# A graph network kernel: the slice layer rebuilt, with rows made once on ScalarE, weights stationary in the pooling, and the division on GpSimd

## The chip, the cores and the metric

The kernel runs on one core of a Trainium2 chip, as one program and one launch. The metric is the device time of a run in microseconds (us); less is better.

## The reference, cut to what matters

A table of 3125 nodes with 256 features passes four layers: a two-step SAGE layer over 50,000 edges, a slice layer, a graph attention layer over the same edges, and a router with four experts. Only the slice layer bears on this change. The reference normalizes the layer's x row by row (`_layernorm`), gives it to this function with 8 heads (H) of 64 features (D) and 64 slices to a head (G), and adds the result to x:

```
SCALE = D ** (-0.5)
B, N, _ = x.shape
fx_mid = (x @ W_fx + b_fx).reshape(B, N, H, D).transpose(0, 2, 1, 3)
x_mid = (x @ W_x + b_x).reshape(B, N, H, D).transpose(0, 2, 1, 3)
temp = jnp.clip(temperature, 0.1, 5.0)
slice_weights = jax.nn.softmax((x_mid @ W_slice + b_slice) / temp, axis=-1)
slice_norm = slice_weights.sum(axis=2)
slice_token = jnp.einsum('bhnc,bhng->bhgc', fx_mid, slice_weights)
slice_token = slice_token / (slice_norm[..., None] + 1e-05)
q = slice_token @ W_q
k = slice_token @ W_k
v = slice_token @ W_v
attn = jax.nn.softmax(jnp.einsum('bhgc,bhkc->bhgk', q, k) * SCALE, axis=-1)
out_slice = jnp.einsum('bhgk,bhkc->bhgc', attn, v)
out_x = jnp.einsum('bhgc,bhng->bhnc', out_slice, slice_weights)
out_x = out_x.transpose(0, 2, 1, 3).reshape(B, N, INNER)
return out_x @ W_out + b_out

```

The kernel takes the pooling first: `slice_token` is the weights' sum over the normalized rows, then times W_fx, plus the norm times b_fx.

## The kernel before, in words

Nodes lie in tiles of 128 (one to a partition): `BUCKETS` = 25 tiles hold nodes, and `T` = 26 is that number made even; the 26th is empty. Each stage is a `Block`: the engines run their own programs in it, tied by semaphores, and meet at its end. The order of the work on an engine is the order in which its program is written. `Steps.do` issues an instruction and waits for its end before the next; `Steps.did` issues it alone. All data is float32, and every float32 matmul that isn't a transpose shows as two MATMUL rows in the trace.

`slice_layer` (L1871) runs five stages.

1. `layer_stats` (L601): from the sums that `tile_stats` left in `c.bn`, VectorE makes each node's mean and 1/deviation, with a square root on ScalarE.
2. A block in `slice_layer` (L1889) folds W_slice and the temperature into W_x: 24 small products on TensorE (`wlp`, L1917, and `blp`, L1918), which wait for VectorE's copy `bxw` (L1896), then four VectorE instructions that make `wl` and `bl`.
3. `slice_weights` (L1937), two tiles to a turn. VectorE normalizes a tile into `srows` (`rows`, L1958); TensorE transposes it (L2036), ScalarE copies the transpose out (L2011), and TensorE multiplies it by `wl`, 512 columns wide (L2045). VectorE adds `bl`, takes each head's maximum and subtracts it (`logits`, L1969 to L1971). ScalarE takes the exponential into `sw` (L2016). VectorE sums it per head, inverts the sum and multiplies it by `valid` (L1978 to L1980), normalizes the tile a second time, into `pooling` (L1983), and multiplies the exponentials by the inverse (L1984). TensorE then adds the tile to the pooled sums (L2053): three products with a half of `pooling`, or the ones, as the stationary side and the tile's 512 weights as the moving side. Six products with zeros open the sums (L2057) and six close them (L2069), counted in MATMUL rows; VectorE copies the sums out (L2001).
4. `slice_attention` (L2077): a chain of small products on TensorE and evictions on VectorE, one after the other. The division by norm is done here, with a reciprocal over 64x512 elements (L2108). It ends with `zout` (L2134), the 512x256 matrix of the heads' tokens times W_out.
5. `dense` (L639): for each of 26 tiles VectorE copies the 512 weights (L1925), TensorE transposes them (L684), ScalarE copies the transposes out (L709), TensorE multiplies by `zout` (L692), and VectorE adds b_out, adds x and takes the sums of the next layer (L1929, L1931, L598).

GpSimd and the DMA queues have nothing to do in the layer. SyncE loads its weights while the layer before runs (`slice_in`). The next layer (`gat_layer`) starts with `layer_stats` again.

## Time and profile before

| | |
|---|---|
| median of 3 runs | 3415.67 us (3414.46 to 3416.07) |
| the profiled execution | 3416.62 us, span 3414.8 us |
| busy share of the span | TensorE 76%, VectorE 70%, ScalarE 29%, GpSimd 60% |
| stats and folding (stages 1, 2) | 1417.3 to 1434.3, 17.0 us |
| slice_weights (3) | 1434.3 to 1577.2, 142.9 us |
| slice_attention (4) | 1577.2 to 1606.7, 29.5 us |
| dense (5) | 1606.7 to 1667.1, 60.4 us |
| slice layer in all | 249.8 us, 7.3% of the span |

The stages were cut in the timeline at the first instruction of each block, so a stage holds the barrier at its end. Times in the rows are counted from the span's start. The profiled execution lies within 1 us of the median, and it is the one that all durations come from.

### The profile page before, as it was taken

The page shows a single profiled execution, that of the slowest core. Times are in us where ns is not written, and L with a number is a line of the kernel's source. Part 1 is how long each engine was busy: PE and PEld are TensorE (multiplying, and loading weights), DVE is VectorE, ACT ScalarE, POOL GpSimd, SP SyncE. Part 2 cuts the span into 40 slices and gives each one's busy share as a digit, 9 for nine tenths or more (in the row PEclk, how much of TensorE's full clock was granted, in tenths as well). Part 3 has the DMA queues.
Part 4 walks back from the last instruction along what each step waited for, and adds up shares of the span by engine and source line. Part 5 has one row for each costly group of instructions (what it writes and reads, how often), then busy time and mean ns, then how long its engine had stood idle before and what let it go on. Part 6 is the DMA issues. An engine that isn't in the chain of part 4 may idle for free. (4 is left out here: it accounts for less than half of the span.)

```text
span 3414.8 us, 54938 instructions
## 1 busy us (share of the span) xinstructions
PE 2586.1 (76%) x11359; PEld 1800.8 (53%) x11360; DVE 2393.0 (70%) x8470; ACT 1004.7 (29%) x3054; POOL 2047.2 (60%) x2122
## 2 busy tenths in 40 slices
PE   2976776777777777797867887767788884699997
PEld 1213343334433434544756666655667663677776
DVE  6977666556777776696666666666666666577777
ACT  4970000001333333111344555551111112322233
POOL 0777777773777776000077777736777773376763
PEclk9996878877999998898978888877888886699998
DMA  3003334334333435000134444433433343111122
GB/s 130 2 1 100 105 105 147 107 106 90 106 107 106 106 107 97 20 0 0 40 98 111 112 111 111 112 58 92 107 107 107 107 107 46 40 45 28 26 13 79
DMA packets 125104, 273.37 MB, mean 80 GB/s; under 512 B 41402, under 2 KB 67444, under 8 KB 124404
## 3 DMA queue, kind: packets, MB, share of 16 engines
q0 software_dynamic: 92352, 229.23, 27.4%
q1 hardware_dynamic: 32564, 41.97, 3.6%
q8 instruction: 77, 1.26, 0.2%
q14 instruction: 111, 0.91, 0.1%
HBM read 249.27 MB, written 21.66 MB: 79 GB/s over the span
## 5 line engine op out<-in xcount | busy, mean ns | idle before, releaser
L793 POOL DMA_INDIRECT g<-table_dram,graph_src x832 | 792.6, 953 | 305.9 <-PE sum L883 163.3
L883 PE MATMUL sum<-g,oh 128*128 128x257 f32 x1664 | 647.0, 485 | 321.6 <-DMA g<-table_dram,graph_src 121.2
L1273 PE MATMUL sum<-g,oh 128*128 128x260 f32 (+1 forms) x1664 | 569.2, 502 | 207.1 <-DVE g L1198 105.2
L883 PEld LDWEIGHTS sum<-g,oh 128*128 128x128 f32 x1664 | 300.2, 220 | 608.5 <-issue 313.9
L812 DVE TENSOR_TENSOR acc<-acc,sum 128x257 f32 x832 | 351.4, 422 | 331.1 <-PE sum L883 291.9
L1273 PEld LDWEIGHTS sum<-g,oh 128*128 128x128 f32 x1664 | 393.3, 248 | 324.7 <-DVE g L1198 130.0
L1149 POOL DMA_INDIRECT g<-head_dram,graph_src x416 | 404.1, 971 | 131.3 <-issue 99.0
L1149 POOL DMA_INDIRECT g<-heads_dram,graph_src x416 | 400.6, 963 | 131.5 <-issue 89.6
L1168 DVE TENSOR_TENSOR acc<-acc,sum 128x260 f32 (+1 forms) x832 | 352.5, 424 | 29.1 <-PE sum L1273 8.6
L1316 POOL DMA_INDIRECT g<-router_dram,router_src x280 | 264.8, 946 | 111.8 <-issue 70.1
L914 POOL MEMSET weights<- 128x1664 f32 (+2 forms) x3 | 3.2, 1053 | 474.6 <-ACTq L909 450.1
L1225 ACT ACTIVATE g<-g 128x64 f32<-128x64 f32 x832 | 209.9, 334 | 261.6 <-DVE g L1189 261.4
L1249 PEld LDWEIGHTS look<-edm,ohT 128*128 128x128 f32 x1664 | 252.9, 219 | 34.2 <-issue 14.9
L227 ACT ACTIVATE router_left<-router_where,router_field 128x128 f16<-128x128 f16 x474 | 164.1, 393 | 357.0 <-DVE router_where L211 356.9
L1184 DVE TENSOR_TENSOR weights<-g,look 128x32 f32<-128x32 f32 (+1 forms) x208 | 36.7, 176 | 324.9 <-DMA g<-heads_dram,graph_src 167.5
L803 DVE TENSOR_SCALAR oh<-iota,graph_place 128x128 f32<-128x128 f32 x864 | 258.5, 303 | 0.4 <-PEq L548 0.3
L1214 ACT COPY ohT<-flip 128x512 f32<-128x512 f32 x208 | 119.9, 578 | 471.6 <-PE flip L1239 470.4
L1159 DVE TENSOR_SCALAR oh<-iota,graph_place 128x128 f32<-128x128 f32 x832 | 248.0, 302 | 3.8 <-PEq L968 3.8
L1249 PE MATMUL look<-edm,ohT 128*128 x1664 | 227.6, 262 | 5.4 <-ACT ohT L1214 5.2
L2257 PE MATMUL eprod<-w,hid 128*128 128x256 f32 x800 | 192.5, 390 | 11.3 <-DVE eo L2277 11.3
L2243 PE MATMUL hidp<-table,w 128*128 128x256 f32 (+1 forms) x832 | 192.6, 381 | 0.8 <-PEq L1306 0.8
L555 POOL DMA_INDIRECT spots_dram<-graph_pair,graph_cell x110 | 136.5, 1241 | 81.3 <-issue 81.3
(426 smaller groups left out, 4119.4 us busy)
## 6 DMA issues: line engine op xcount, KB each, us to landing
g<-table_dram,graph_src POOLq DMA_INDIRECT x832, 2.8
table_dram<-table SPq DMA_DIRECT2D x26, 260.0 KB, 2.3
x<-in_x SPq DMA_DIRECT2D x2, 3328.0 KB, 13.4
g<-heads_dram,graph_src POOLq DMA_INDIRECT x416, 2.8
g<-head_dram,graph_src POOLq DMA_INDIRECT x416, 2.8
g<-router_dram,router_src POOLq DMA_INDIRECT x280, 2.3
w<-in_w SPq DMA_DIRECT2D x8, 512.0 KB, 5.1
heads_dram<-table SPq DMA_DIRECT2D x13, 272.0 KB, 2.2
```

What stands on the lines that cost most here:

```text
L793: nc.gpsimd.indirect_dma_start(out=g[:, k % RING, :], out_offset=None, in_=c.dram, in_offset=bass.IndirectOffsetOnAxis(ap=slots.src[:, k:k ...
L803: nv.tensor_scalar(oh[:, u, :], c.iota[:, 0:P], slots.place[:, bass.ds(k, 1)], None, ALU.is_equal).then_inc(c.onehots.sem, 1)
L812: nv.tensor_tensor(at, at, total[:, u % 4, 0:W], ALU.add).then_inc(c.added.sem, 1)
L883: nc.tensor.matmul(total[:, u % 4, 0:W], oh[:, u, :], g[:, u, 0:W], start=True, stop=True).then_inc(c.summed.sem, 1)
L1149: nc.gpsimd.indirect_dma_start(out=g[:, k % RING, :], out_offset=None, in_=dram, in_offset=bass.IndirectOffsetOnAxis(ap=slots.src[:, k:k + ...
L1159: nv.tensor_scalar(oh[:, k % RING, :], c.iota[:, 0:P], slots.place[:, k:k + 1], None, ALU.is_equal).then_inc(c.onehots.sem, 1)
L1168: nv.tensor_tensor(at, at, total[:, k % QUAD, 0:W], ALU.add).then_inc(c.added.sem, 1)
L1225: ins = nc.scalar.activation(g[:, k % RING, h * C:(h + 1) * C], g[:, k % RING, h * C:(h + 1) * C], ACT.Identity, scale=g[:, k % RING, widt ...
L1249: ins = nc.tensor.matmul(look[:, q % banks, u, 0:2 * heads], oht[:, q % 2, u, :], flat(c.edm[:, bass.ds(tiles[u], 1), 0:2 * heads]), start ...
L1273: nc.tensor.matmul(total[:, u, 0:W], oh[:, k % RING, :], g[:, k % RING, 0:W], start=True, stop=True).then_inc(c.summed.sem, 1)
L1316: nc.gpsimd.indirect_dma_start(out=g[:, k % RING, :], out_offset=None, in_=dram, in_offset=bass.IndirectOffsetOnAxis(ap=slots.src[:, k:k + ...
L2243: ins = self.nc.tensor.matmul(self.hidp[:, half % 3, hb % 2, 0:cols], self.w1[:, e % 2, k, hb * P:(hb + 1) * P], self.xt[:, k, pair * 2 * ...
```

## The change

- **Stages 1 and 2** become one block, `slice_begin`. TensorE's 16 `wlp` products wait for the weights alone and go ahead of the 8 `blp` products, which wait for `bxw`. A new row of numbers, `shift` = -mean/deviation, is made for ScalarE.
- **Stage 3**: ScalarE normalizes each tile once, as scale * x + shift, into a ring of six `srows` with a 257th column of ones. Both the transposes and the pooling read it. VectorE keeps add, maximum, subtraction, sum and reciprocal; GpSimd multiplies the exponentials by the inverse sums, in place. The pooling takes four pieces of 128 weights as the stationary side and the row with its ones (257 columns) as the moving side, four products to a tile. The products with zeros go; the sums stay in PSUM. 25 tiles, one to a turn, written out without a loop.
- **New block `slice_means`**: divides the pooled sums by norm + 1e-5 with a per-partition factor, turns them (12 transposes) and copies them out, with a row of shares norm/(norm + 1e-5).
- **Stage 4**: the token comes straight out of TensorE (8 more products add shares * b_fx); five VectorE instructions ahead of q, k, v, the reciprocal among them, become one copy. b_out/8 is added to `zout`.
- **Stage 5**: 25 tiles; TensorE transposes `sw` in place (`given`), VectorE's copy and its add of b_out go.

```
--- before.py
+++ after.py
-def dense(nc, c, halves, width, weights, prep, post, store=None, after=None, keep=None):
+def dense(nc, c, halves, width, weights, prep, post, store=None, after=None, keep=None, given=None, tiles=T):
...
+            if not given:
+                for t in range(4):
+                    prepare(t)
+            for t in range(tiles):
+                if t + 4 < tiles and not given:
                     prepare(t + 4)
                 finish(t)
...
+        def post(v, t, prod):
+            x = c.x[:, t, :]
+            v.do(nc.vector.tensor_tensor(x, x, prod, ALU.add))
+            return tile_stats(nc, c, t)
+
+        dense(nc, c, 4, D, lambda h: zout[:, h, :], None, post, given=lambda t: sw[:, t, :], tiles=BUCKETS)
...
+            def logits(t):
+                u = t % 2
+                dve.wait_ge(c.product.sem, prod_at + t + 1)
+                v.do(nv.tensor_tensor(lg[:, u, :], prod[:, u, :], bl[:, :], ALU.add))
+                v.do(nv.tensor_reduce(mx[:, u, 0, :], by_head(lg[:, u, :]), AX.X, ALU.max))
+                nv.tensor_tensor(by_head(lg[:, u, :]), by_head(lg[:, u, :]), last(mx[:, u, 0, :], G), ALU.subtract).then_inc(c.ready.sem, 1)
+
+            def weights(t):
+                u = t % 2
+                dve.wait_ge(c.expo.sem, expo_at + t + 1)
+                v.do(nv.tensor_reduce(sums[:, u, :], by_head(sw[:, t, :]), AX.X, ALU.add))
+                if t >= 2:
+
+                    dve.wait_ge(c.weighted.sem, weighted_at + t - 1)
...
+                    nv.reciprocal(mx[:, u, 1, :], sums[:, u, :]).then_inc(c.divisor.sem, 1)
...
+            logits(0)
+            for t in range(N):
+                if t + 1 < N:
+                    logits(t + 1)
+                weights(t)
...
+        @block.gpsimd
+        def _(pool):
+            for t in range(N):
+                pool.wait_ge(c.divisor.sem, divisor_at + t + 1)
+                nc.gpsimd.tensor_tensor(by_head(sw[:, t, :]), by_head(sw[:, t, :]), last(mx[:, t % 2, 1, :], G), ALU.mult).then_inc(c.weighted.sem, 1)
...
+            def normal(t):
+
+                if t >= RING_:
+                    act.wait_ge(c.taken.sem, pooled_at + t - RING_ + 1)
+                nc.scalar.activation(rows[:, t % RING_, 0:D], c.x[:, t, :], ACT.Identity, scale=c.stat[:, t, 1:2],
+                                     bias=shift[:, t:t + 1]).then_inc(c.rows_in.sem, 1)
...
+            def pool(t):
+                pe.wait_ge(c.weighted.sem, weighted_at + t + 1)
+                for k in range(4):
+                    ins = nc.tensor.matmul(pooled[:, k, 0:D + 1], sw[:, t, k * P:(k + 1) * P], rows[:, t % RING_, :], start=(t == 0), stop=(t == N - 1))
+                ins.then_inc(c.taken.sem, 1)
+
             turn(0)
             turn(1)
             multiply(0)
...
+            for t in range(N):
+                if t + 2 < N:
+                    turn(t + 2)
+                if t + 1 < N:
+                    multiply(t + 1)
+                if t >= 1:
+                    pool(t - 1)
+            pool(N - 1)
...
+def slice_means(nc, c, pooled, meant, shares):
...
+            v.do(nv.tensor_scalar(total[:, :, 0], pooled[:, :, D], EPS, None, ALU.add))
+            v.do(nv.reciprocal(total[:, :, 1], total[:, :, 0]))
+            v.did(nv.tensor_tensor(means[:, :, D], pooled[:, :, D], total[:, :, 1], ALU.mult))
+            c.inverted = v.at + v.n
+            for b in range(2):
+                v.did(nv.tensor_scalar(means[:, b, 0:D], pooled[:, b, 0:D], total[:, b, 1:2], None, ALU.mult))
+            c.averaged = v.at + v.n
+            dve.wait_ge(c.product.sem, done + 1)
+            v.did(nv.tensor_copy(meant[:, 0, :], turned[:, 0, :]))
+            v.did(nv.tensor_copy(shares[:, :], sharep[:, :]))
...
-                v.did(nv.tensor_tensor(by_head(st), by_head(norm), last(bfx, G), ALU.mult))
-                v.do(nv.tensor_scalar(den, norm, EPS, None, ALU.add))
-                v.do(nv.reciprocal(den, den))
                 dve.wait_ge(c.product.sem, done + 1)
-                v.do(nv.tensor_tensor(st, st, tokp[:, :], ALU.add))
-                v.did(nv.tensor_tensor(st, st, den, ALU.mult))
+                v.did(nv.tensor_copy(st, tokp[:, :]))
...
-                        ins_ = mm(hs(tokp, h), wfx[:, kk, h * G:(h + 1) * G], pooled[:, kk, h * G:(h + 1) * G], kk == 0, kk == 1)
+                        mm(hs(tokp, h), wfx[:, kk, h * G:(h + 1) * G], meant[:, kk, h * G:(h + 1) * G], kk == 0, False)
+                    ins_ = mm(hs(tokp, h), hs(bfx, h), hs(shares, h), False, True)
```

VectorE in the middle of `slice_weights` before, for one tile (`sprod` is TensorE's product, `slog` the logits, `smx` the maxima and sums, `sw` the exponentials):

```order
L1969 TENSOR_TENSOR slog<-sprod,bl 128x512 [waits product]
L1970 TENSOR_REDUCE smx<-slog 128x8 [waits dve_step]
L1971 TENSOR_TENSOR slog<-slog,smx 128x512 [waits dve_step]
L1978 TENSOR_REDUCE smx<-sw 128x8 [waits expo]
L1979 RECIPROCAL smx<-smx 128x8 [waits dve_step]
L1980 TENSOR_SCALAR smx<-smx,valid 128x8 [waits dve_step]
L635 TENSOR_SCALAR pooling<-x,stat 128x256 [waits taken]
L1984 TENSOR_TENSOR sw<-sw,smx 128x512 [waits dve_step]
```

The same place after the change:

```order
L1984 TENSOR_TENSOR slog<-sprod,bl 128x512 [waits product]
L1985 TENSOR_REDUCE smx<-slog 128x8 [waits dve_step]
L1986 TENSOR_TENSOR slog<-slog,smx 128x512 [waits dve_step]
L1991 TENSOR_REDUCE ssums<-sw 128x8 [waits expo]
L2000 RECIPROCAL smx<-ssums 128x8 [waits weighted,dve_step]
```

Five instructions are left of nine (the ninth, `srows`, stands in its own group before), and the reciprocal has a new wait on GpSimd's multiplication of two tiles ago.

TensorE after the change, one tile in the middle of `slice_weights`:

```order
L2051 MATMUL sflip<-ident,srows 128x128 [waits feature_major,rows_in]
L2051 MATMUL sflip<-ident,srows 128x128
L2059 MATMUL sprod<-wl,srowsT 128x512 [waits ready,feature_major]
L2059 MATMUL sprod<-wl,srowsT 128x512
L2065 MATMUL spool<-srows,sw 128x257 [waits weighted]
L2065 MATMUL spool<-srows,sw 128x257 x3
```

The transposes are those of tile t+2, the product that of t+1, the pooling that of t-1; before, it was four transposes, four products of 512 columns and six poolings of 512 columns to a pair, with the poolings waiting for VectorE's L1984. They now wait for GpSimd.

## Rows read from the trace of the kernel before

**Rows 1.** Windows, one to a stage: us, busy us (x instructions), PEclk, DMA share, GB/s.
```profile
1417.30:1434.30 17.00, 10.47 (x48) 10.31 (x48) 5.08 (x16) 0.32 (x1) 0.00 (x0) 0.57 0.00 0
1434.30:1577.20 142.90, 130.83 (x324) 57.43 (x324) 118.17 (x235) 27.16 (x53) 0.00 (x0) 0.97 0.00 0
1577.20:1606.70 29.50, 15.99 (x108) 10.60 (x108) 13.81 (x18) 0.63 (x1) 0.00 (x0) 0.61 0.00 1
1606.70:1667.10 60.40, 58.28 (x312) 51.02 (x312) 42.05 (x104) 15.22 (x26) 0.00 (x0) 0.97 0.00 1
```
**Rows 2.** Timeline of VectorE, one turn of slice_weights: start us, us, instruction.
```profile
1497.11 0.80 DVE L635 TENSOR_SCALAR srows<-x,stat 128x256 f32 x2
1497.82 0.68 DVE L1978 TENSOR_REDUCE smx<-sw 128x8 f32 x1
1498.54 0.20 DVE L1979 RECIPROCAL smx<-smx 128x8 f32<-128x8 f32 x1
...
1502.80 0.69 DVE L1969 TENSOR_TENSOR slog<-sprod,bl 128x512 f32<-128x512 f32 x1
...
1504.85 0.68 DVE L1969 TENSOR_TENSOR slog<-sprod,bl 128x512 f32<-128x512 f32 x1
...
1507.06 0.79 DVE L635 TENSOR_SCALAR srows<-x,stat 128x256 f32 x2
```
**Rows 3.** Timeline of TensorE in the same turn.
```profile
1504.93 1.02 PE L2053 MATMUL spool<-sw,ones 128*128 x2
1505.79 0.60 PE L2036 MATMUL sflip<-ident,srows 128*128 128x128 f32 x4
1506.22 3.60 PE L2045 MATMUL sprod<-wl,srowsT 128*128 128x512 f32 x8
```
**Rows 4.** Lines L1705 and L2456: GpSimd's tensor_tensor; duration ns min/median/max, first and last start.
```profile
L1705 POOL TENSOR_TENSOR folded<-gw,rows x2: 1175/1176/1177, 2259.4 to 2260.6; 128x512 f32<-128x512 f32 x2
L2456 POOL TENSOR_TENSOR x<-x,acc x8: 725/902/907, 3368.9 to 3395.2; 128x256 f32<-128x256 f32 x8
```
**Rows 5.** Lines L2423 and L2277: VectorE beside that GpSimd work.
```profile
L2423 DVE SCALAR_TENSOR_TENSOR x<-acc,gates,x x14: 472/942/947, 3371.4 to 3407.1; 128x256 f32<-128x256 f32 x14
L2277 DVE TENSOR_TENSOR eo<-eprod,rows x6: 406/412/425, 3368.0 to 3392.8; 128x256 f32<-128x256 f32 x6
```
**Rows 6.** ScalarE: line L2484, and a group of slice_weights (busy us, mean ns).
```profile
L2484 ACT ACTIVATE acc<-acc,gates x8: 496/499/502, 3367.7 to 3393.4; 128x256 f32<-128x256 f32 x8
L2011 ACT COPY srowsT<-sflip 128x256 f32<-128x256 f32 x26 | 9.6, 371 | 43.8 <-PE sprod L2045 22.9 <-PE sflip L2036 20.9
```
**Rows 7.** Timeline at the start of slice_weights.
```profile
1441.33 3.60 PE L2045 MATMUL sprod<-wl,srowsT 128*128 128x512 f32 x8
1443.26 0.69 DVE L1969 TENSOR_TENSOR slog<-sprod,bl 128x512 f32<-128x512 f32 x1 [1.28 <-PE sprod L2045]
```
**Rows 8.** Timeline of dense, TensorE, two tiles.
```profile
1619.22 1.89 PE L692 MATMUL prod<-zout,rowsT 128*128 128x256 f32 x8
...
1621.39 0.81 PE L692 MATMUL prod<-zout,rowsT 128*128 128x256 f32 x3
```
**Rows 9.** Timeline of slice_attention.
```profile
1577.54 2.05 PE L2146 MATMUL tokp<-pooled,table 128*64 128x64 f32 x32 [2.12 <-PEq L1951]
...
1578.60 3.34 DVE L2108 RECIPROCAL tok<-tok 64x512 f32<-64x512 f32 x1
...
1583.43 3.57 PE L2146 MATMUL qkvp<-tok,table 64*64 64x512 f32 x4 [3.84 <-DVE tok L2111]
```
**Rows 10.** The layer before's last product (timeline), and windows that bear on TensorE's clock.
```profile
1414.87 1.10 PE L692 MATMUL prod<-sw,rowsT 128*128 128x256 f32 x4 [0.28 <-DVE bn L598]
...
1418.00:1420.00 2.00, 0.00 (x0) 0.00 (x0) 1.17 (x6) 0.32 (x1) 0.00 (x0) 0.93 0.00 0
1420.00:1430.00 10.00, 9.16 (x43) 9.20 (x44) 0.97 (x3) 0.00 (x0) 0.00 (x0) 0.50 0.00 0
1380.00:1400.00 20.00, 17.51 (x81) 12.60 (x79) 19.10 (x54) 4.98 (x14) 0.00 (x0) 1.00 0.01 1
```

More of the change, by code:

```diff
@@ L696, in _ @@
             turn(1)
-            for t in range(T):
-                if t + 2 < T:
+            for t in range(tiles):
+                if t + 2 < tiles:
                     turn(t + 2)
@@ L713, in taken @@
                 after(t).then_inc(c.scaled.sem, 1)
-            for t in range(T):
+            for t in range(tiles):
                 copied(t)
@@ L738, in dense @@
             c.stored.base += 16 * turns
-        for s in (c.rows_in, c.flipped, c.feature_major, c.product, c.taken):
-            s.base += T
+        for s in (c.flipped, c.feature_major, c.product, c.taken):
+            s.base += tiles
+        if not given:
+            c.rows_in.base += tiles
         if after:
@@ L1973, in weights @@
-            def weights(i):
-                for u in range(2):
-                    t = i * 2 + u
-                    sv = flat(sw[:, bass.ds(t, 1), :]).rearrange("p (h g) -> p h g", h=SH)
-                    dve.wait_ge(c.expo.sem, expo_at + i * 2 + u + 1)
-                    v.do(nv.tensor_reduce(mx[:, u, 1, :], sv, AX.X, ALU.add))
-                    v.do(nv.reciprocal(mx[:, u, 1, :], mx[:, u, 1, :]))
-                    v.did(nv.tensor_scalar(mx[:, u, 1, :], mx[:, u, 1, :], c.valid[:, bass.ds(t, 1)], None, ALU.mult))
-                    dve.wait_ge(c.taken.sem, pooled_at + i * 2 + (u - 1))
-                    v.do(normalized(nc, c, b[:, u, :], t))
-                    nv.tensor_tensor(sv, sv, last(mx[:, u, 1, :], G), ALU.mult).then_inc(c.weighted.sem, 1)
@@ L1986, in _ @@
[L1986 to L2001 removed]
+            dve.wait_ge(c.slice_in, 16 * len(SLICE_ROOM))
@@ new lines, in _ @@
+            v.did(nv.tensor_copy(bxw[:, :, :], last(bx, P)))
+            c.wide = v.at + v.n
+            v.did(nv.tensor_tensor(mean, bn[:, :, 1], bn[:, :, 4], ALU.add))
+            v.do(nv.tensor_tensor(rstd, bn[:, :, 1], bn[:, :, 4], ALU.subtract))
+            v.do(nv.tensor_tensor(rstd, rstd, rstd, ALU.mult))
+            v.did(nv.tensor_scalar(mean, mean, 0.5, None, ALU.mult))
+            v.do(nv.tensor_scalar(rstd, rstd, 0.25, None, ALU.mult))
+            v.do(nv.scalar_tensor_tensor(rstd, bn[:, :, 2], 1.0 / D, rstd, ALU.mult, ALU.add))
@@ new lines, in _ @@
+            v.did(nv.scalar_tensor_tensor(rstd, bn[:, :, 5], 1.0 / D, rstd, ALU.mult, ALU.add))
+            c.varied = v.at + v.n
+            v.do(nv.tensor_scalar(invt[:, :], row(c.rows, "temp"), 0.1, 5.0, ALU.max, ALU.min))
+            v.did(nv.reciprocal(invt[:, :], invt[:, :]))
+            dve.wait_ge(c.act_step.sem, c.act_step.base + 1)
+            v.do(nv.reciprocal(rstd, rstd))
+            v.did(nv.scalar_tensor_tensor(shift[:, :], mean, -1.0, rstd, ALU.mult, ALU.mult))
+            dve.wait_ge(c.product.sem, c.product.base + 1)
@@ L2002, in _ @@
+            for k in range(2):
+                v.did(nv.tensor_tensor(by_head(wl[:, k, :]), by_head(wlp[:, k, :]), last(invt[:, :], G), ALU.mult))
+            v.do(nv.tensor_tensor(by_head(bl[:, :]), by_head(blp[:, :]), mid(row(c.rows, "b_slice"), SH), ALU.add))
+            v.did(nv.tensor_tensor(by_head(bl[:, :]), by_head(bl[:, :]), last(invt[:, :], G), ALU.mult))
             v.end()
@@ L2018, in _ @@
[L2018 to L2024 removed]
+            a = Steps(act, c.act_step)
+            act.wait_ge(c.dve_step.sem, c.varied)
+            a.did(nc.scalar.activation(rstd, rstd, ACT.Sqrt, bias=c.eps[:, 0:1]))
+            a.end()
         @block.tensor
         def _(pe):
[L2028 removed]
@@ L2060, in _ @@
             multiply(0)
-            with pe.Fori(0, turns - 2) as i:
-                turn(i + 2)
-                multiply(i + 1)
-                pool(i)
-            multiply(turns - 1)
-            pool(turns - 2)
-            pool(turns - 1)
-            for n in range(3):
-                ins = nc.tensor.matmul(pool_[:, n, :], c.zero[:, :], zero, start=False, stop=True)
-            ins.then_inc(c.taken.sem, 1)
-        for s in (c.rows_in, c.flipped, c.feature_major, c.product, c.ready, c.expo, c.weighted):
-            s.base += T
@@ L2133, in _ @@
                 dve.wait_ge(c.product.sem, done + 6)
-                v.did(nv.tensor_copy(zout[:, :, :], zp[:, :, :]))
+                v.wait()
+                v.did(nv.tensor_tensor(zout[:, :, :], zp[:, :, :], mid(part[:, :], 4), ALU.add))
                 v.end()
```

273 lines of the change are left out of this document (131 added, 142 removed).

## The prediction

> **What bounds the kernel now.** I read the windows of the slice layer's stages first [rows 1]: 17.0 + 142.9 + 29.5 + 60.4 = 249.8 us, one after the other, with a barrier between them and nothing of another layer beside them. Whatever a stage loses comes off the end in full. In slice_weights TensorE is busy 92% and VectorE 83%, so the busy shares name TensorE. The timeline of VectorE says otherwise [rows 2]: one turn (two tiles) takes 1507.06 - 1497.11 = 9.95 us, and in it each instruction starts as the one before ends. TensorE's own work in a turn, from its timeline [rows 3]: two MATMUL rows of 512 columns start 0.86 apart (0.43 each), four transposes take 0.43 (0.107 each). 20 of the first and 4 of the second make 9.0 us. So VectorE's in-order chain sets 4.98 us to a tile, and TensorE stands 0.5 behind it. Dense is bound by TensorE: products of two tiles start 2.17 us apart [rows 8], for 12 rows of 0.214 and 0.107. Attention is a chain of waits in which TensorE's clock is mostly low (0.61) [rows 1].
>
> **slice_weights, per tile.** VectorE loses both normalizations, the multiplication by `valid` and the long multiplication. Add to the next instruction behind the subtraction is 1504.85 - 1502.80 = 2.05; sum and reciprocal are 0.72 + 0.24 [rows 2]. That is 3.0 us. TensorE: transposes 0.215, product 4 x 0.43 = 1.72, pooling 8 rows of 257 columns, 8 x 0.216 = 1.73 by the pace of dense: 3.66 us. ScalarE gains a normalization, 0.50 from the nearest SBUF-to-SBUF row of 256 columns [rows 6], beside a copy (0.37) and an exponential, which together were 27.2/26 = 1.04 [rows 1]: 1.5 us. GpSimd: its tensor_tensor of 128x512 took 1.18, and one of 256 took 0.73 to 0.90 [rows 4]. So 1.18 is the low end; twice the slowed 256-column one, 1.80, is one upper end, and twice 1.18 = 2.35 the farther one, as the broadcast runs along the inner dimension here and nowhere in the trace. I take 1.18: it is the same size, and what slowed the others is not beside it, as shown below.
>
> No engine alone sets the period, a loop of waits does. TensorE finishes the product of tile t+1; VectorE adds 0.22 later (product rows from 1441.33, four of 0.43, add at 1443.26 [rows 7]), and goes add, maximum, subtraction, 2.05, then the sum of tile t, 0.72, and its reciprocal, 0.20. GpSimd follows 0.1 later for 1.18, and 0.2 later TensorE may pool tile t. In TensorE's order stands the product of t+2 ahead of that pooling, and transposes and the product of t+3 behind it. From product t+1 to product t+3: 0.22 + 2.05 + 0.72 + 0.20 + 0.1 + 1.18 + 0.2 + 1.73 + 0.215 + 1.72 = 8.3 us for two tiles, 4.15 to a tile. TensorE idles about 0.5 of each, VectorE 1.1. The reciprocal's new wait (GpSimd two tiles ago) was met some 4 us earlier, and the ring of six rows is released 1 us ahead of ScalarE. GpSimd runs from 3.3 to 4.5 us behind a product, in VectorE's gap and beside the start of its next add. The add has one input in PSUM; such an instruction kept its 0.41 us in the stretch of GpSimd work, where one with two SBUF inputs went from 0.47 to 0.94 [rows 5]. The subtraction, which has two, starts 1.4 us later. So the price of sharing stays away.
>
> The Trainium skill (GPSIMD Engine Reference, Key points) speaks against this move: for elementwise work VectorE is about twice as fast, and GpSimd contends with VectorE instructions that have two SBUF inputs. The page's rate of some 2.2 ns to an element (Elementwise, side-by-side cycle accounting) would put 512 elements at an estimated 1.1 to 1.3 us, which the row of 1.18 bears out.
>
> The stage: TensorE's six opening rows (0.86 each at the low clock, twice 0.43: 5.2 us) and six closing ones (2.6) go. The head to the first product is a normalization, transposes, a copy and a product at the low clock, some 5.7 us. Then 24 x 4.15, less 2 since the first two tiles wait for no pooling, 8 for the last tile's way through all engines, and 0.5 for its end and the barrier: 5.7 + 97.6 + 8.1 + 0.5 = 112 us, for 142.9: **-31**.
>
> **The beginning (stages 1, 2).** TensorE ran 48 rows in 10.5 us at clock 0.50 [rows 1, 10], behind `bxw` and VectorE's statistics. Its last product had ended at 1415.97 and its clock fell near the end of the window 1418 to 1420 [rows 10]. Now it begins with the block, less than 2 us after that product. At the low clock throughout the block ends some 3 us earlier; if the clock stays at its upper level, 0.107 to a row, 8 us earlier. I take that it falls where it did: the first 20 rows at 0.107, 28 at 0.213, then VectorE's four instructions of 512 columns (2.7) and the barrier: 12 us for 17.0: **-5**. ScalarE's square root and VectorE's two more small instructions lie beside TensorE's rows. Without this block's idle wait nothing else comes due: SyncE's loads are long done.
>
> **slice_means** is new: three small VectorE instructions (0.6), two of 256 columns (0.8), 12 transposes (1.3 at the upper clock, 2.6 at the lower), two copies (1.4), latencies and a barrier: **+5.3**. The copy whose place it takes (L2001) stood in the 142.9.
>
> **Attention.** Before, q, k and v waited for the reciprocal of 3.34 and two more, until 1583.43, 5.9 us into the stage [rows 9]. Now 48 rows for 32 at 0.064 (2.05/32) take 3.1, plus 0.2 and a copy of 0.7: 4.1, so 1.8 less. More depends on the clock, which this stage lost (0.61 on the mean), once TensorE had idled for 3.84 behind the token products. That idle time is 1.1 now. If the clock holds to the next long pause, q/k/v and q times k run at the upper level, an estimated 3.5 us less in 7: 24 us. If it falls in slice_means instead, where TensorE has only transposes and pauses, the 48 rows take twice as long: 30.5. Between 24 and 30.5 I take 27: **-2.5**. b_out/8 rides on the copy that was there.
>
> The Trainium skill (TensorE: Matmul & The Clock Gate, PE-mode transpose) has it that transposes do not count as busy the same way. By that rule alone the clock would fall in slice_means, attention would take 30.5, and the sum would be 3 us higher.
>
> **Dense.** 25 tiles for 26, -2.2; no copy ahead of the first transposes, -0.6; one VectorE instruction less behind the last product, -0.4: **-3.1**. The 25 copies and 25 adds that VectorE loses are worth nothing else, since TensorE sets the 2.17 and its work per tile is the same.
>
> **The sum.** -31 - 5 + 5.3 - 2.5 - 3.1 = -36 us against the profiled execution's 3416.6 (span 3414.8 and 1.8 around it). The median is 1 us lower, so I forecast 3415.7 - 36 = **3379.7**, 1.05% less. A measurement of this kernel can tell about 0.2% (7 us) from no change.
>
> **The rivals.**
> - *TensorE sets the pace.* If latencies are shorter than I count, or the loop of waits settles in another order, 3.66 to a tile is the floor: 24 x 0.49 = 12 us less, 3368. For it: TensorE is 88% busy in my own forecast. Against: the loop's terms are all measured but 0.3 us of it, and it stands 0.5 above. Chance 0.12.
> - *Port and broadcast.* GpSimd's multiplication costs 1.8 to 2.35, because VectorE's instructions beside it or the broadcast slow it. Half of each extra microsecond lands on a tile: 0.31 to 0.59 x 25 = 8 to 15 us more, 3387 to 3394. For it: the 0.90 and 0.94 of rows 4 and 5. Against: the subtraction is not beside it. The Trainium skill's GPSIMD Engine Reference (Key points) leads here. Chance 0.22.
> - *The clock, on the other side.* TensorE now pauses 0.5 us in each tile. If those pauses cost it the upper clock, its rows double: 7.3 us to a tile, 25 x (7.3 - 4.15) = 79 us more, 3458, slower than before. It decides from a low clock in 46% of the stage on. Against: in the window 1380 to 1400 TensorE was busy 88% with a clock of 1.00 [rows 10], just the share that I expect here. Chance 0.03.
> - *GpSimd as the bound.* It would need 4.0 us to an instruction to eat the 36 (36/25 = 1.44 to a tile, twice that on 1.18), over three times its row of the same size. Chance 0.01, slower or even.
> - *The change doesn't do what it says*: ScalarE is late with rows. It has 1.5 us of work to a period of 4.15 and runs two tiles ahead; I give it 0.02, at 3385.
>
> **How the numbers follow.** The forecast's own case has 0.60, and within it the two clock terms (begin -3, attention +-3) and a GpSimd price up to 1.5 (+4) give 3373 to 3387. The range reaches to the first rival and through most of the second: 3366 to 3394. Faster by over 0.2% in all but the clock and GpSimd-bound cases: 0.95; same 0.02; slower 0.03.
>
> **What would show it.** VectorE's five instructions at 0.2 to 0.7 us with about 1.1 us idle to a tile, put down to TensorE's product; GpSimd's at 1.18 with 25 of them; TensorE waiting some 0.5 for GpSimd ahead of each pooling; clock 1.00 from a few us into the stage; slice_weights near 112, slice_means 5, attention 24 to 30, dense 57. Wrong would be: no wait for GpSimd (the first rival), a multiplication of 1.5 or more or a subtraction near 1.2 (the second), a granted clock under 0.9 in the loop (the third).

## The result and the profile after

The changed kernel took 3378.35 us (median of 4 runs, 3375.72 to 3378.55), the one before on the same chip 3415.07 (3411.89 to 3416.07): a ratio of 0.9892, 95% interval 0.9876 to 0.9908. The forecast was 3379.7. A second measurement on another chip gave 3376.73 against 3411.50, ratio 0.9899 (0.9883 to 0.9916).

The profiled execution took 3375.72 us, its span 3373.9. The windows of its stages answer to [rows 1]. The columns are the window, its length, busy us (x instructions) of TensorE, weight loads, VectorE, ScalarE and GpSimd, TensorE's granted clock, DMA share and GB/s:

```profile
1413.90:1425.30 11.40, 8.12 (x48) 7.96 (x48) 5.21 (x17) 0.32 (x1) 0.00 (x0) 0.63 0.00 0
1425.30:1535.50 110.20, 99.35 (x350) 60.81 (x350) 71.93 (x127) 36.58 (x76) 26.05 (x25) 0.96 0.00 1
1535.50:1540.10 4.60, 1.53 (x12) 1.16 (x12) 2.56 (x7) 1.42 (x3) 0.00 (x0) 1.00 0.00 0
1540.10:1570.90 30.80, 20.43 (x124) 13.67 (x124) 9.04 (x14) 0.63 (x1) 0.00 (x0) 0.55 0.00 1
1570.90:1628.00 57.10, 56.78 (x299) 49.83 (x300) 20.38 (x48) 14.64 (x25) 0.00 (x0) 0.94 0.00 1
```

These are the beginning, slice_weights, slice_means, attention and dense. Dense goes on to 1629.5, so it takes 58.6. The layer takes 11.4 + 110.2 + 4.6 + 30.8 + 58.6 = 215.6 us where it took 249.8: 34.2 less. The span fell by 40.9. Of the other 6.7, the layer begins 3.4 earlier, after gathers that the change doesn't touch, and 3.3 lie behind it. The start of the layer varied by more than that among the profiles below (1414.3 to 1420.1), and the code ahead of it is the same in all. The span without the layer is 3165.0 before, 3158.4 in this profile and 3160.5 to 3165.1 in two others whose code outside the layer is the same (v11, v10), so the 6.7 can't be put down to the change.

Two tiles of slice_weights on TensorE, which answers to [rows 3]; the bracket is the idle time before a row and what ended it:

```profile
1479.55 2.00 PE L2065 MATMUL spool<-srows,sw 128*128 128x257 f32 x8 [0.51 <-POOL sw L2015]
1481.39 0.38 PE L2051 MATMUL sflip<-ident,srows 128*128 128x128 f32 x2
1481.61 1.88 PE L2059 MATMUL sprod<-wl,srowsT 128*128 128x512 f32 x4
1483.32 1.90 PE L2065 MATMUL spool<-srows,sw 128*128 128x257 f32 x8
...
1487.67 2.00 PE L2065 MATMUL spool<-srows,sw 128*128 128x257 f32 x8 [0.51 <-POOL sw L2015]
```

The same two tiles on VectorE, which answers to [rows 2]:

```profile
1479.08 0.69 DVE L1984 TENSOR_TENSOR slog<-sprod,bl 128x512 f32<-128x512 f32 x1 [0.70 <-PE sprod L2059]
...
1483.53 0.69 DVE L1984 TENSOR_TENSOR slog<-sprod,bl 128x512 f32<-128x512 f32 x1 [1.47 <-PE sprod L2059]
1484.25 0.69 DVE L1985 TENSOR_REDUCE smx<-slog 128x8 f32<-128x512 f32 x1
1484.97 0.69 DVE L1986 TENSOR_TENSOR slog<-slog,smx 128x512 f32<-128x512 f32 x1
1485.58 0.68 DVE L1991 TENSOR_REDUCE ssums<-sw 128x8 f32<-128x512 f32 x1
1486.30 0.20 DVE L2000 RECIPROCAL smx<-ssums 128x8 f32<-128x8 f32 x1
1487.20 0.69 DVE L1984 TENSOR_TENSOR slog<-sprod,bl 128x512 f32<-128x512 f32 x1 [0.70 <-PE sprod L2059]
```

Poolings start 3.77 and 4.35 apart in turn, 8.12 to two tiles: a loop of waits, that is, instructions on several engines that each wait for the one before, until the first waits for the last. The pooling at 1487.67 waits for GpSimd, which waited for the reciprocal of 1486.30, which stands behind the add of 1483.53, which waited for a product that stood behind the pooling of 1479.55. Nobody is full: VectorE waits 0.70 and 1.47, TensorE 0.51. From the groups of the same stage (busy us, mean ns, idle before), the two engines that took work over:

```profile
L2015 POOL TENSOR_TENSOR sw<-sw,smx 128x512 f32<-128x512 f32 x25 | 26.0, 1042 | 152.7 <-DVE smx L2000 152.6
...
L2023 ACT ACTIVATE srows<-x,shifts,stat 128x256 f32<-128x256 f32 x25 | 14.7, 599 | 8.8 <-PEq L1910 8.8
```

### The profile page after: what moved, and what is told of

It is laid out like the page before. It is cut to its first block and busy times, and to the rows that moved or that the text cites. A ratio compares the mean times of both kernels' runs of the same rounds, so it can differ in the third digit from the quotient of the medians.

```text
span 3373.9 us, 54381 instructions
## 1 busy us (share of the span) xinstructions
PE 2553.6 (76%) x11401; PEld 1801.7 (53%) x11402; DVE 2326.9 (69%) x8313; ACT 1014.6 (30%) x3079; POOL 2072.7 (61%) x2147
## 5 line engine op out<-in xcount | busy, mean ns | idle before, releaser
L1172 DVE TENSOR_TENSOR acc<-acc,sum 128x260 f32 (+1 forms) x832 | 352.7, 424 | 31.8 <-PE sum L1277 10.3
L1188 DVE TENSOR_TENSOR weights<-g,look 128x32 f32<-128x32 f32 (+1 forms) x208 | 36.7, 176 | 320.6 <-DMA g<-heads_dram,graph_src 164.6
L2313 PE MATMUL eprod<-w,hid 128*128 128x256 f32 x800 | 192.9, 390 | 10.9 <-DVE eo L2333 10.9
L2313 PEld LDWEIGHTS eprod<-w,hid 128*128 128x128 f32 x800 | 152.3, 194 | 31.8 <-issue 11.8
```

The source lines that it names most:

```text
L1172: nv.tensor_tensor(at, at, total[:, k % QUAD, 0:W], ALU.add).then_inc(c.added.sem, 1)
L2313: ins = self.nc.tensor.matmul(self.prod[:, d % 2, 0:D], self.hid[:, n % 2, hb, u * P:(u + 1) * P], self.w2[:, e % 2, hb, :], start=(hb == ...
```

## The experiments

The stages of every profile are read from one set of marks on VectorE and TensorE: first instruction of the layer (its copy to `bxw`), of slice_weights (the memset of `srows`), of slice_means, of attention, of dense, and of what follows. In us, with the start of the layer:

| profile | start | begin | weights | means | attention | dense | layer |
|---|---|---|---|---|---|---|---|
| changed | 1414.3 | 11.1 | 110.4 | 4.6 | 30.8 | 58.6 | 215.5 |
| changed again (v11) | 1417.5 | 10.9 | 109.0 | 4.6 | 31.9 | 57.3 | 213.7 |
| v1 multiply on VectorE | 1417.3 | 10.7 | 104.7 | 4.6 | 31.1 | 58.3 | 209.4 |
| v2 pool one tile later | 1417.4 | 13.5 | 98.8 | 4.6 | 31.0 | 58.4 | 206.2 |
| v10 the same again | 1418.9 | 11.1 | 98.0 | 4.6 | 31.6 | 57.6 | 202.9 |
| v3 GpSimd twice | 1417.5 | 11.1 | 129.6 | 4.6 | 32.3 | 58.5 | 236.1 |
| v4 GpSimd beside subtraction | 1416.4 | 10.6 | 125.3 | 4.6 | 31.1 | 58.3 | 230.0 |
| v5 kept busy | 1420.0 | 13.5 | 109.5 | 4.9 | 28.4 | 56.0 | 212.3 |
| v6 v2 + v5 | 1420.1 | 11.7 | 99.5 | 4.9 | 29.7 | 56.0 | 201.9 |
| v7 rows on VectorE | 1415.8 | 10.7 | 109.4 | 4.6 | 31.8 | 57.4 | 213.9 |
| v8 rows stationary | 1419.3 | 10.8 | 122.3 | 4.6 | 31.6 | 57.7 | 227.0 |
| v9 busy between tokens | 1415.3 | 11.0 | 98.1 | 4.9 | 24.8 | 56.0 | 194.9 |
| v12 v9 without GpSimd | 1417.3 | 13.5 | 99.4 | 4.9 | 24.8 | 56.0 | 198.6 |

Where the code of a stage is the same, its length still varies between profiles: the beginning from 10.6 to 13.5, attention from 30.8 to 32.3, dense from 57.3 to 58.6. The theory was the loop of waits, with TensorE's clock as the price of what follows. Its rivals were that GpSimd's speed or the shared port decides, that TensorE is full, and that the order of instructions and the clock don't matter.

**v1, the multiplication on VectorE.** One run, 3375.17 us.
```
-                nv.reciprocal(mx[:, u, 1, :], sums[:, u, :]).then_inc(c.divisor.sem, 1)
+                v.do(nv.reciprocal(mx[:, u, 1, :], sums[:, u, :]))
+                nv.tensor_tensor(by_head(sw[:, t, :]), by_head(sw[:, t, :]), last(mx[:, u, 1, :], G), ALU.mult).then_inc(c.weighted.sem, 1)
...
```
(GpSimd's program in the block and VectorE's wait for it are gone as well.)

> The changed kernel, with the long multiplication back on VectorE, behind the reciprocal; GpSimd does nothing in the layer. Theory (a loop of waits through two tiles sets 4.07 us to a tile): from the reciprocal's start to the pooling it took 1.37 us through GpSimd; on VectorE it takes 0.24 + 0.69 + about 0.15 = 1.08. So the loop gets shorter by 0.3 in 8.1, some 3.9 us to a tile, and slice_weights goes from 110.2 to about 106.5 us, although VectorE's own work rises from 3.0 to 3.6 to a tile. Rival (VectorE's load counts, and GpSimd relieves it): 0.6 more to a tile, about 125 us.

slice_weights came to 104.7, some 5 less than in the changed kernel. The pooling rows of its TensorE timeline, 7.73 to two tiles:

```profile
1501.82 2.00 PE L2054 MATMUL spool<-srows,sw 128*128 128x257 f32 x8
...
1505.59 1.91 PE L2054 MATMUL spool<-srows,sw 128*128 128x257 f32 x8
...
1509.55 2.00 PE L2054 MATMUL spool<-srows,sw 128*128 128x257 f32 x8
```
VectorE's multiplication takes 0.69 where GpSimd's took 1.04 in the same place of the loop, and the period fell by 0.39. So GpSimd brings nothing here: once the rows are made by ScalarE, VectorE has room for the multiplication (it still waits 0.35 for every second product), and is quicker in the loop. A single run's total, 3 us under the changed kernel's, doesn't show it by itself; the stage and the period do.

**v2 and v10, the pooling one tile later.**
```
-                if t >= 1:
-                    pool(t - 1)
+                if t >= 2:
+                    pool(t - 2)
+            pool(N - 2)
```


> The changed kernel, with TensorE pooling tile t-2 instead of t-1 in step t. Theory: the loop of waits is cut, since the pooling no longer waits for GpSimd; TensorE's own 3.66 us to a tile is left, 24 x 0.41 = 10 us less: slice_weights about 100.5 us, no idle time of TensorE put down to GpSimd. Rival (the period is set by an engine or by what slows GpSimd, not by the order of TensorE's work): 110 us as it is.

> The kernel of v2_pool_one_tile_later again, now with an interval: by its stages it should be 11 us under the changed kernel, 3367 to 3370 median; the rival is that its one look was a lucky run, 3374 or more.

One run took 3369.15; then, beside the changed kernel on one chip, 3368.61 (3365.13 to 3372.32), ratio to before 0.9872 (0.9855 to 0.9888), where the changed kernel had 0.9899. These two intervals overlap a little, but the slowest of the four runs here (3372.32) is under the fastest of the four there (3375.55). Its timeline shows no idle time on TensorE, 3.67 to a tile, and the waits view (us in total, times, longest) shows who waits instead:

```profile
1503.09 1.90 PE L2065 MATMUL spool<-srows,sw 128*128 128x257 f32 x8
...
1506.76 1.90 PE L2065 MATMUL spool<-srows,sw 128*128 128x257 f32 x8
...
1510.43 1.90 PE L2065 MATMUL spool<-srows,sw 128*128 128x257 f32 x8
```
```profile
ACT srows L2023 <- PE spool L2065: 41.8, 19, 2.3
DVE slog L1984 <- PE sprod L2059: 12.7, 19, 0.7
```
The loop is open and TensorE is full. VectorE's and GpSimd's instructions take what they took (692 and 1042 ns), and only the place of one call changed: this shows that the waits set the changed kernel's 8.12.

**v3, GpSimd multiplies something else first.** A spare 128x512 multiplication ahead of the real one. One run, 3403.00 us.
```
+                g.do(idle(t))
                 nc.gpsimd.tensor_tensor(by_head(sw[:, t, :]), by_head(sw[:, t, :]), last(mx[:, t % 2, 1, :], G), ALU.mult).then_inc(c.weighted.sem, 1)
```


> The changed kernel, with a second multiplication of 128x512 on GpSimd, on spare tensors, ahead of the real one. Theory: half of what GpSimd takes lands on each tile, (1.04 + about 0.1) / 2 = 0.57, 24 times: slice_weights about 124 us. If GpSimd were off the path: 110. If all of it landed: 137.

```profile
L2015 POOL TENSOR_TENSOR spare<-spare 128x512 f32<-128x512 f32 x25 | 31.7, 1267 | 65.9 <-DVE smx L2000 65.9
L2019 POOL TENSOR_TENSOR sw<-sw,smx 128x512 f32<-128x512 f32 x25 | 26.4, 1056 | 2.0
```
Poolings of 1502.34, 1511.81 and 1521.27 give 9.47 to two tiles. That is 1.35 over the change, for an added 1.27: GpSimd's time enters the loop once per two tiles, as the prediction had it. The stage's 129.6 lies between the 124 of the theory and the 137 of "all of it", so the stage alone would not decide; the period does, with 1.35 x 12.5 = 17 of the 19 us. I had priced the spare multiplication like the real one; it cost 1.27 for 1.04. The clock fell once, too: behind TensorE's wait of 4.01 us for GpSimd ahead of the first pooling it was 0.50 from 1444 to 1447. In the changed kernel that wait is 2.26 long, and the clock stayed at 1.00.

**v4, GpSimd beside the subtraction.** Two spare multiplications behind the real one. One run, 3395.32 us.
```
                 nc.gpsimd.tensor_tensor(by_head(sw[:, t, :]), by_head(sw[:, t, :]), last(mx[:, t % 2, 1, :], G), ALU.mult).then_inc(c.weighted.sem, 1)
+                g.do(idle(t))
+                g.do(idle(t))
```


> The changed kernel, with two more multiplications on GpSimd, on spare tensors, behind the real one, so that they run while VectorE adds, takes the maximum and subtracts. They delay nothing by a wait. Port theory: the subtraction (two inputs in SBUF) goes from 0.69 to 1.2 to 1.7 us, the add (PSUM and SBUF) and the maximum keep theirs; half of the subtraction's loss lands on each tile, 6 to 12 us more in slice_weights (116 to 122). Rival (no sharing for this subtraction, whose second input is a broadcast of 8 numbers): 0.69 and 110 us.

The groups of its slice_weights:

```profile
L2015 POOL TENSOR_TENSOR spare<-spare 128x512 f32<-128x512 f32 x50 | 67.4, 1347 | 2.0
...
L1986 DVE TENSOR_TENSOR slog<-slog,smx 128x512 f32<-128x512 f32 x25 | 37.5, 1498 | 0.9
...
L2018 POOL TENSOR_TENSOR sw<-sw,smx 128x512 f32<-128x512 f32 x25 | 26.0, 1042 | 28.1 <-DVE smx L2000 27.1
L1984 DVE TENSOR_TENSOR slog<-sprod,bl 128x512 f32<-128x512 f32 x25 | 17.2, 689 | 22.6 <-PE sprod L2065 21.7
L1985 DVE TENSOR_REDUCE smx<-slog 128x8 f32<-128x512 f32 x25 | 17.2, 686 | 0.8
```
```profile
1485.27 2.00 PE L2071 MATMUL spool<-srows,sw 128*128 128x257 f32 x8 [1.21 <-POOL sw L2018]
...
1522.21 2.00 PE L2071 MATMUL spool<-srows,sw 128*128 128x257 f32 x8 [1.20 <-POOL sw L2018]
...
1531.38 2.00 PE L2071 MATMUL spool<-srows,sw 128*128 128x257 f32 x8 [1.20 <-POOL sw L2018]
```
The subtraction, two inputs in SBUF, went from 692 to 1498 ns; the add, with one in PSUM, and the maximum, with one input, stayed. The port rival's mechanism exists, then, and in the changed kernel the multiplication just isn't beside it (692 there). The Trainium skill's GPSIMD Engine Reference (Key points) names this contention for two SBUF inputs, and the 1498 agrees. The stage grew by 15 us, more than I had expected. From 1485.27 to 1531.38 five pairs of tiles take 9.22 each, 1.10 more than in the changed kernel: the subtraction stands in the loop once per two tiles, and the one that stands there takes 1.67 (at 1490.69) for 0.69. So half of its loss landed on each tile, as in the theory, and the loss was at the upper end: 1.10 x 12.5 = 14 of the 15 us.

**v7, the rows on VectorE.** One run, 3377.66 us.
```
+                if t + 4 < N:
+                    normal(t + 4)
```
(in VectorE's loop behind `weights(t)`, with `normal` as VectorE's `tensor_scalar`, and out of ScalarE's.)

> The normalization (once per tile, 256 columns) on VectorE instead of ScalarE, in front of the sum of the tile. Theory (a loop of waits through VectorE sets 8.13 to two tiles): the normalization stands behind the subtraction in VectorE's order; where it falls in VectorE's wait for the product it costs nothing, where it stands between the subtraction of tile t+1 and the sum of tile t it adds its own 0.3 to 0.5 to the loop of two tiles: slice_weights 110.2 + 4 to 6 = 114 to 116. Rival (VectorE's idle time covers it): 110 within 1.

The rival's number came, 109.4, and not the theory's 114 to 116. The normalization took 364 ns on VectorE, 599 on ScalarE. It starts right behind the reciprocal, outside the chain from add to reciprocal, and falls into VectorE's wait for the product: the waits of 0.70 and 1.47 us before the adds became 0.42 and 1.25, and poolings start 8.18 apart to two tiles, for 8.12. The 0.06 is on GpSimd: its multiplication starts beside the normalization and takes 1.10 for 1.04. I had placed the normalization in the loop without following its order. So long as GpSimd multiplies, it doesn't matter here who makes the rows; with rows and multiplication both on VectorE it was not tried.

**v8, rows stationary.** One run, 3394.59 us.
```
-                for k in range(4):
-                    ins = nc.tensor.matmul(pooled[:, k, 0:D + 1], sw[:, t, k * P:(k + 1) * P], rows[:, t % RING_, :], start=(t == 0), stop=(t == N - 1))
+                for k, left in enumerate((rows[:, t % RING_, 0:P], rows[:, t % RING_, P:D], c.ones[:, :])):
+                    ins = nc.tensor.matmul(pooled[:, k, :], left, sw[:, t, :], start=(t == 0), stop=(t == N - 1))
...
```


> The pooling with the rows stationary and the weights moving, three products of 512 columns instead of four of 257 (six rows of the profile at 0.216 x 2 = 0.43 of the clock 1.00 pace per pair, so 1.29 x 2 = 2.6 us for 1.73). The pooled sums then stand in another layout than slice_means reads, so the layer's result is not computed; its timing of the other stages stands. Theory (TensorE's pooling is in the loop of waits once for two tiles, and TensorE's own work is then 3.66 + 0.85 = 4.5 to a tile): TensorE becomes the bound, 4.5 to a tile, slice_weights 119 to 121. Rival (the orientation doesn't matter, since the loop of waits has room): slice_weights within 2 of 110.

```profile
1483.03 1.88 PE L2065 MATMUL spool<-sw,srows 128*128 128x512 f32 x4
1484.75 1.02 PE L2065 MATMUL spool<-sw,ones 128*128 128x512 f32 x2
1485.61 0.38 PE L2051 MATMUL sflip<-ident,srows 128*128 128x128 f32 x2
1485.83 1.88 PE L2059 MATMUL sprod<-wl,srowsT 128*128 128x512 f32 x4
1487.55 1.88 PE L2065 MATMUL spool<-sw,srows 128*128 128x512 f32 x4
```
No idle time, 4.52 to a tile, 122.3 us: TensorE is the bound. So of the 32.7 us that slice_weights lost, some 12 need the stationary weights. The other 20 are not all VectorE's relief: 25 tiles at 4.52 for 4.98 are 11.5 of them, and the remaining 9 go with the empty 26th tile and the products with zeros, which left too. Those parts were not run one by one.

**v5 and v6, TensorE kept busy.** `busy` multiplies zeros into a bank that nobody reads yet, in TensorE's waits of slice_means and slice_attention.
```
+def busy(nc, c, out, n):
+    for _ in range(n):
+        nc.tensor.matmul(out, c.zero[:, 0:out.shape[0]], c.zero[:, 0:1].broadcast_to([P, 512]), start=True, stop=True)
...
+                busy(nc, c, qkvp[:, 2, :], 1)
                 pe.wait_ge(c.dve_step.sem, c.marks[0])
...
+                busy(nc, c, attp[:, :], 2)
                 pe.wait_ge(c.dve_step.sem, c.marks[1])
```


> Products of zeros (512 columns, two rows of the profile each) fill TensorE's waits in slice_means and slice_attention. Theory (the stage after slice_weights is long because the clock falls to its lower level there, near 1543 in the token products of the changed kernel, and stays low into dense): attention, 30.8 us now, comes to 20 to 24, and dense loses 2 to 3 of its 58.6, since its first six microseconds run at the upper level. Total 8 to 12 us less than the changed kernel. Rival 1 (the clock falls in the token products whatever stands beside them, as these are only 64 columns long): attention 28 or more, no gain or a loss of 1 to 3 us, as the zeros are then in the way at the low level. Rival 2 (the stage is a chain of other engines, and the clock matters little): the clock is 1.00 in it and attention still over 27.

> The pooling one tile later (as in v2_pool_one_tile_later), the zeros of v5_keep_busy, and two products of zeros behind the first layer product of slice_begin. If the gains are of different places they add: 11 less in slice_weights by the run before, 8 to 12 in attention and dense if the clock is what costs there, 1 to 4 in the beginning: 3350 to 3358. If the clock in attention can't be held: near 3369. Rival (TensorE is the bound of slice_weights, and zeros can't help it): slice_weights stays at 98.8, which is also what the first theory expects there.

v5 took 3378.72 us (ratio 0.9889, 0.9872 to 0.9905): no gain in the total that can be told from the changed kernel. In its window 1552:1553 the clock is 0.99, in 1553:1554 it is 0.50, and its q, k and v still take 3.67. It had fallen at the end of the token products, 5.0 us behind their start, as the product of zeros behind them began (1552.92). Dense did gain, 56.0 for 58.6 (57.3 in v11), as it now began at the upper clock, and attention took 28.4: the part of rival 1 that the clock falls with the token products held, the part that nothing is gained in these stages did not. In its profile, means, attention and dense are 4.7 us shorter than in the changed kernel's first, but the beginning is 2.4 longer and the layer starts 5.7 later. v6 took 3369.09 (0.9856, 0.9839 to 0.9872), 9.6 under v5 on the same chip: in the profiles slice_weights is 10.0 shorter and the rest of the layer as long as in v5, within 0.5. The clock fell 3.1 us into its token products. The two products of zeros in its beginning stand behind the block's last product, not behind its first, and show no gain (11.7, against 10.6 to 11.1 in nine profiles and 13.5 in three).

**v9, a longer product between the token products.** v2 with v5's zeros (the product behind the token products is 256 columns wide here), and behind every second head:
```
+                    if h % 2 == 1 and h < SH - 1:
+                        busy(nc, c, qkvp[:, 2, 0:256], 1)
```


> v2_pool_one_tile_later, with the zeros of v5_keep_busy in slice_means and slice_attention, and now one product of 256 zero columns behind every second head of the token products too, which in v5_keep_busy and v6_combined were where the clock fell (1552.9, 1539.3). Theory (a run of 64-column products alone loses the clock, and long ones between them keep it): the token products take 5.0 + 1.3 us, q, k and v run at the upper level (3.67 and 1.91 us become 1.8 and 1.0), attention comes to 24 to 25 us (28.4 in v5_keep_busy, 30.8 in the changed kernel), dense to 55; total 3356 to 3361. Rival (something else than the length of the products lowers the clock there): it falls again in or behind the token products, attention 28 or more, total 3363 or more.

It took 3360.44 us (3356.91 to 3362.59), ratio 0.9851 (0.9834 to 0.9867), beside v11 with 3376.73: 16.3 us or 0.5% under the changed kernel on the same chip. v2's step alone (v10) gave 8.1 of it. Against the kernel before, its ratio is no other than v6's 0.9856, as v6 ran on a chip whose run of the kernel before took 3416.19 for 3411.50 here; what the new products bring is read on this chip (the slowest run of v9 is under the fastest of v10, 3365.13) and in the stage, 24.8 for v6's 29.7. The clock was 1.00 through all of attention and dense:

```profile
1529.00:1553.90 24.90, 23.86 (x152) 12.33 (x152) 9.05 (x15) 0.63 (x1) 0.00 (x0) 1.00 0.00 1
1553.90:1609.90 56.00, 54.55 (x300) 47.75 (x300) 21.23 (x50) 14.56 (x25) 0.00 (x0) 1.00 0.00 1
```
```profile
1536.47 1.93 PE L2212 MATMUL qkvp<-tok,table 64*64 64x512 f32 x4 [0.20 <-DVE tok L2176]
1538.24 1.09 PE L2212 MATMUL qkvp<-table,tok 64*64 64x64 f32 x16
```

**v11, the changed kernel again**, on the chip of v9 and v10:

> The changed kernel as it is, on this chip, for comparison: 3375 to 3381 median. Its profile tells whether the beginning (11.4 us in its first profile) and the start of the layer (1414.0) vary by themselves: if the clock in the beginning falls by chance, they come out at 11 to 14 and 1414 to 1420, as they did in the experiments, whose code there is the same.

Its median lies in what was expected, its layer starts at 1417.5 and its beginning takes 10.9. So the start does vary by itself, and a single profile doesn't carry a claim below some 6 us in the start of the layer, 3 in the beginning and 1.5 in attention or dense.

**v12, v9 without GpSimd.**

> v9_busy_between_tokens with the multiplication on VectorE (as in v1_multiply_on_vector): does the best version need GpSimd? VectorE's chain of a tile is then 3.70 us (1501.75 to 1505.45 in v1_multiply_on_vector, where it ran without a wait), TensorE's work 3.67. Theory (with the pooling a tile later the loop of waits is open, and only the fuller engine counts): 3.70 to 3.75 to a tile, slice_weights 98 to 101 (98.1 with GpSimd), total within 3 us of 3360.4. Rival (an engine without any slack runs late somewhere in each tile, so that two full engines lose more than either): 3.85 or more to a tile, slice_weights 102 or more, total 3364 or more.

It took 3362.30 us (3358.32 to 3364.61), ratio 0.9853 (0.9837 to 0.9870). Poolings start at 1480.91, 1484.58 and 1488.25, 3.67 apart, slice_weights 99.4. VectorE's adds start 3.60 to 3.61 apart, and it waits for no product between 1440 and 1505 (its only waits for products in the stage are the first two, 6.1 and 0.2 us):

```profile
1478.97 0.68 DVE L1984 TENSOR_TENSOR slog<-sprod,bl 128x512 f32<-128x512 f32 x1
...
1482.57 0.68 DVE L1984 TENSOR_TENSOR slog<-sprod,bl 128x512 f32<-128x512 f32 x1
...
1486.18 0.69 DVE L1984 TENSOR_TENSOR slog<-sprod,bl 128x512 f32<-128x512 f32 x1
```
So both engines are full, and neither makes the other late: the rival's 3.85 did not come. The best version doesn't need GpSimd either.

## Why the prediction came out as it did

- **slice_weights, predicted 112, measured 110.2.** The mechanism was right: a loop of 8.3 to two tiles, measured 8.12, with TensorE waiting 0.51 for GpSimd in it and VectorE 1.1 to a tile. The mis-sized terms are GpSimd's multiplication (1.18 taken, 1.04 measured) and the steps around it: from reciprocal to pooling 1487.67 - 1486.30 = 1.37, where I had 0.20 + 0.1 + 1.18 + 0.2 = 1.68. One detail was off: TensorE waits for GpSimd ahead of every second pooling, not of each. That the loop was right does not make the move to GpSimd a good one: the prediction did not price the multiplication left on VectorE, and v1 has the loop shorter that way. The Trainium skill (GPSIMD Engine Reference, Elementwise — side-by-side cycle accounting) measures 2.6 cycles to an element, an estimated 2.2 ns at its 1.2 GHz; this row has 1042/512 = 2.0 ns.
- **ScalarE's normalization** took 0.60 and not 0.50. It ran ahead and cost nothing.
- **The beginning, 12, measured 11.4.** The clock fell in the window 1416 to 1418, near where I put it. In three experiments (v2, v5, v12) the beginning took 13.5; in all three the clock fell in the 2 us around the block's first product (0.83, 0.71, 0.78 in that window, 0.50 in the next), while v11 kept 1.00 in both of these windows and fell in the one behind them (0.60).
- **slice_means, 5.3, measured 4.6.** The clock stayed at 1.00, and the 12 transposes took 1.5 us (1537.21 to 1538.74) where the 5.3 had 1.3, so what was sized too high is the latencies and the barrier.
- **Attention, 27, measured 30.8: the step that failed.** It was to lose 2.5 us and gained 1.3. I took a middle between a clock that holds to the next long pause (24) and one that falls in slice_means (30.5; its own terms, 27.7 and 3.1, make 30.8). The clock fell at neither place, but in the middle of the token products, with TensorE busy all the time:

```profile
1542.00:1543.00 1.00, 1.00 (x11) 0.80 (x11) 0.00 (x0) 0.00 (x0) 0.00 (x0) 1.00 0.00 0
1543.00:1544.00 1.00, 1.00 (x9) 0.81 (x9) 0.00 (x0) 0.00 (x0) 0.00 (x0) 0.60 0.00 0
1544.00:1545.00 1.00, 1.00 (x9) 0.77 (x8) 0.00 (x0) 0.00 (x0) 0.00 (x0) 0.50 0.00 0
```
```profile
1547.54 3.67 PE L2201 MATMUL qkvp<-tok,table 64*64 64x512 f32 x4 [0.78 <-DVE tok L2165]
1551.01 1.91 PE L2201 MATMUL qkvp<-table,tok 64*64 64x64 f32 x16
```
  So q, k, v and q times k ran at the low clock as before ([rows 9], 3.57 there), which by my own sum gives 29.5 - 1.8 = 27.7 for the stage. The second part of the miss is a mis-sized term: the 48 token rows took 6.4 us (1540.38 to 1546.8), not 3.1. Even at the upper clock they take 0.63 to a head of six, 0.105 to a row, where the 32 of before took 0.064; the new ones alternate with products whose stationary and moving sides lie on one partition (`shares`), and what that has to do with it was not tried. 27.7 + 3.3 = 31.0, measured 30.8. v9 came to 24.8, near my lower end of 24, with slower token rows and 1.5 us of zeros in them, because more rows ran faster at the upper clock than I had counted. The rule of the Trainium skill that transposes don't count as busy the same way (TensorE: Matmul & The Clock Gate, PE-mode transpose) gave 30.5 by a fall in slice_means. The time came out close to that, but the place did not: the window of slice_means has 1.00. Why the clock falls stays open. In all eleven profiles without the 256-column products it fell, from 0.6 us (v3) to 5.0 us (v5) behind the start of the token products, and the kernel before kept 1.00 through 2.05 us of such rows. So the short products alone don't set the moment, and the transposes and pauses of slice_means may have prepared the fall; this was not told apart from the token products' own part.
- **Dense, 57.3, measured 58.6.** It began at the low clock, for 6.4 us, where the kernel before had it low for 4.2 (1606.7 to 1610.9). At half the pace 2.2 us more of it cost 1.1, a term that I had put at nothing. The copies and adds that went left TensorE's pace as it was. Before, then after:

```profile
1610.00:1611.00 1.00, 1.00 (x6) 0.88 (x5) 0.43 (x1) 0.07 (x1) 0.00 (x0) 0.56 0.00 0
```
```profile
1577.00:1578.00 1.00, 1.00 (x8) 0.78 (x7) 0.44 (x2) 0.42 (x1) 0.00 (x0) 0.83 0.00 0
```
- **The sum.** The layer lost 34.2 where I had 36.3. Its misses had both signs: attention was forecast 3.8 too short and dense 1.3, and slice_weights, means and beginning together 3 too long. The median fell by 36.7 against the runs beside it, and the forecast of the total came out within 1.4 us. That is closer than the steps were, and in part luck: the layer's own 34.2 (36.1 in v11) is read in a profile in which the stretches around it differ by 6.7 us for no reason of the change.
- **The rivals.** TensorE at 3.67 to a tile was close, one reordered call away (v2). The port rival was right in its mechanism and wrong in its place (v4). A clock that falls in the loop did not happen in the changed kernel: 1.00 from 1440 to 1530. In v3, with longer waits, it did once, for 3 us.

## What to carry to other kernels

When no engine is full, write down the loop of waits and count how often each instruction stands in it. Here moving one call by a tile took 11 us off the stage, while moving a multiplication to an idle but slower engine inside the loop cost 5. Behind a dense stage, read the clock window by window and not as a mean over the stage: it cost 8 us in attention and dense (v10 against v9). With zeros in the waits alone it was up again when dense began, but not for q, k and v (v5, v6); with longer products of zeros between the short ones it held to the end.

## What the runs showed of the hardware that was not expected

- TensorE's granted clock fell from its upper level (2.4 GHz) to its lower (1.2 GHz) while the engine was busy 1.00 with back-to-back products of 64 columns: 2.9 us into them in the changed kernel, 1.2 in v11, 1.6 in v10, 0.6 in v3, 3.1 in v6, and at their end, 5.0, in v5. With a 256-column product of zeros behind every second head, beside the zeros of v5, it held (v9, v12); the 256-column products without the other zeros were not tried. In the kernel before it held through 32 such rows, 2.05 us [rows 9], and fell 3.84 us of idle time later (1.00 in the window 1580.0 to 1583.4, 0.52 in the one to 1587.0).
- The products that held the clock multiply nothing but zeros; data in their place were not tried.
- GpSimd's 128x512 multiplication in place with a broadcast second input took 1042 ns, one of three separate tiles without a broadcast 1267 ns (v3) and, beside VectorE's subtraction, 1347 ns (v4). Beside VectorE's normalization the first took 1.10 us (v7).
- Beside GpSimd's spare multiplications (v4), a VectorE subtraction with two SBUF inputs took 2.2 times as long (1498 for 692 ns), an add with one of its inputs in PSUM (689) and a maximum with one input (686) no longer.
- The beginning took 10.6 to 11.1 us or 13.5 with the same code, by where the clock fell; why it fell earlier in some executions was not settled.
